# Value products of attention and mLSTM with the probabilities as stationary weights and the row sums as a 33rd column, in a fused decoder layer

**Profiler page.** How to read it: one execution, slowest core, us unless ns; L and a number is a source line. 1 busy time by engine, 2 the same in 40 slices (tenths; PEclk the granted TensorE clock), 3 DMA queues, 4 the chain that set the end, 5 groups by cost and what they waited for, 6 DMA issues and landing times. The chain is left out here.

```text
span 2093.4 us, 35701 instructions
## 1 busy us (share of the span) xinstructions
PE 1867.1 (89%) x11010; PEld 1182.9 (57%) x11011; DVE 1196.3 (57%) x2474; ACT 652.2 (31%) x1358; POOL 694.4 (33%) x754
## 2 busy tenths in 40 slices
PE   3878999999999999999999999998979999999990
PEld 2456565756657576665757566575644444444440
DVE  2557766766776676777667667777442222222225
ACT  1142433425243333423333242433302212221224
POOL 3124133332413323232333324133123444444430
PEclk7789999999999999999999999999979999999995
DMA  7154242334424234441423344242334667666559
GB/s 273 41 120 108 52 119 66 94 93 105 112 49 119 71 89 111 88 118 41 118 71 88 99 101 111 48 99 62 102 105 80 137 164 166 150 121 140 91 78 334
DMA packets 151848, 226.95 MB, mean 108 GB/s; under 512 B 32449, under 2 KB 107201, under 8 KB 149057
## 3 DMA queue, kind: packets, MB, share of 16 engines
q1 hardware_dynamic: 101616, 132.94, 24.6%
q0 software_dynamic: 38336, 92.38, 18.8%
q10 hardware_dynamic: 11792, 0.61, 0.4%
HBM read 94.70 MB, written 48.83 MB: 69 GB/s over the span
## 5 line engine op out<-in xcount | busy, mean ns | idle before, releaser
L1554 PE MATMUL ps<-ug_w,rowsT 128*128 x640 | 293.0, 601 | 7.8 <-SPq L1403 4.5
L1554 PEld LDWEIGHTS ps<-ug_w,rowsT 128*128 128x128 f32 x640 | 122.8, 193 | 163.7 <-issue 163.7
L1443 POOL DMA_INDIRECT sum_rows<-y_sb,pairs x80 | 127.4, 1592 | 248.2 <-DVE y_sb L1521 131.4
L976 DVE RECIPROCAL arden<-ps 128x256 f32<-128x256 f32 x64 | 112.5, 1758 | 138.0 <-PE ps L1300 134.4
L1043 PE MATMUL ps<-wqkv_sb,xT_sb 128*128 128x256 f32 (+1 forms) x512 | 172.8, 491 | 15.5 <-ACT maskr_sb L524 15.5
L1509 DVE SCALAR_TENSOR_TENSOR silu<-tanh,ps 128x256 f32<-128x256 f32 x80 | 33.7, 421 | 251.8 <-ACT tanh L1464 251.8
L948 DVE SCALAR_TENSOR_TENSOR weighted<-ps,decay 128x384 f32<-128x384 f32 x256 | 140.3, 553 | 61.0 <-PE ps L1169 46.2
L931 DVE TENSOR_REDUCE smax<-ps 128x2 f32<-128x512 f32 x256 | 163.9, 682 | 16.9 <-PE ps L1226 16.9
L476 POOL DMA_INDIRECT routed_ids<-pair_w,pos_w x64 | 64.2, 1002 | 323.3 <-DVE pair_w L747 287.7
L641 ACT ACTIVATE probs<-ps 128x1024 f32<-128x1024 f32 x128 | 130.7, 1025 | 111.7 <-PE ps L1277 111.5
L620 ACT ACTIVATE decay<-ps,g_col 128x256 f32<-128x256 f32 x256 | 121.7, 475 | 132.7 <-PE ps L1152 87.2
(11 more groups left out here) (253 smaller groups left out, 3831.3 us busy)
## 6 DMA issues: line engine op xcount, KB each, us to landing
q_stack<-qkT_hi SPq DMA_DIRECT2D x128, 128.0 KB, 3.7
mk_stack<-ctxT_hi SPq DMA_DIRECT2D x128, 128.0 KB, 4.8
mq_stack<-qkT_hi SPq DMA_DIRECT2D x128, 128.0 KB, 2.4
ug_w<-in_expert_ug SPq DMA_DIRECT2D x16, 1024.0 KB, 5.3
xT_sb<-in_xT SPq DMA_DIRECT2D x16, 512.0 KB, 3.4
x_sb<-in_x POOLq DMA_DIRECT2D x16, 512.0 KB, 4.0
ctxT_sb<-in_ctxT POOLq DMA_DIRECT2D x16, 512.0 KB, 3.7
q_stack<-qkT_lo SPq DMA_DIRECT2D x64, 128.0 KB, 4.4
```

The source lines that it names most:

```text
L976: nc.vector.reciprocal(arden[:, :], ps[:, 6 + c % 2, cols]).then_inc(arden_done.sem, 1)
L1443: pool.indirect_dma_start(out=sum_dram, out_offset=bass.IndirectOffsetOnAxis(ap=tables.pairs[:, m, 0:1], axis=0), in_=y_sb[:, m % W, :], i ...
L1554: ins = nc.tensor.matmul(ps[:, 2 + k % 2, :], rowsT[:, k % 2, c, :], ug_w[:, bass.ds(slot, 1), c, :].rearrange("p o n -> p (o n)"), start= ...
```

**Old kernel.**

| what | value |
|---|---|
| median of three runs | 2094.1 us (2091.92 to 2099.4) |
| profiled execution: own time, span | 2094.97 us, 2093.4 us |
| PE (TensorE matmul) busy | 1867.1 us, 89% |
| PEld (weight load, overlaps PE) busy | 1182.9 us, 57% |
| DVE (VectorE) busy | 1196.3 us, 57% |
| ACT (ScalarE) busy | 652.2 us, 31% |
| mean granted TensorE clock | 0.957 of full speed |

**Task.**

```python
# attention: 16 heads of 32, 4 key/value heads
attn = jax.nn.softmax(scores, axis=-1)
out = jnp.einsum('bhst,bthd->bshd', attn, v)

# mLSTM: 16 heads of 32, values are the context
C = qk * D                                   # D: lower-triangular decay matrix
normalizer = jnp.maximum(jnp.abs(C.sum(-1, keepdims=True)), jnp.exp(-max_log_D))
Cn = C / (normalizer + EPS)
h = jnp.einsum('bhst,bhtd->bhsd', Cn, vh)
# then a layernorm of h over each head
```

**Patch.** The roles of the value products are exchanged. The probabilities become the stationary weights, in blocks of 128 keys x 128 queries, and the values are streamed, with a column of ones as the 33rd, so that one product gives values and row sums, token by feature. Attention issues four products a head (two query blocks, two key blocks), mLSTM three (one block is zero). The mLSTM result needs no transpose any more; ScalarE reads it from PSUM in three groups of up to seven heads. The attention result is divided row by row on VectorE and then transposed on TensorE (turn_att) and copied by ScalarE. Bank 6, which held the mLSTM sums, takes the score products of odd heads while attention scores run. The gate product writes 64 instead of 128 output partitions. Some buffers are laid out anew.

```diff
+HX = HD + 1
+HB = 7
...
+        def rows_of(g):
+            hs = slice(HB * g, min(HB * g + HB, H))
+            n = hs.stop - hs.start
+            return hs, ps[:, 4 + g, 0:ST * n * HX].rearrange("p (t h d) -> p t h d", t=ST, d=HX)
+
         def qk2_bank(h):
-            return 3 if h % 2 and not FIRST_S <= h < MAXIMA_AT else 0
+            return 0 if h % 2 == 0 else 6 if FIRST_S <= h < MAXIMA_AT else 3
...
# ScalarE
-                def take_numT(half):
-                    wait(act, av2_pair, y, PAIRS // 2 * (half + 1))
-                    nc.scalar.copy(numT[:, half, :], ps[:, 4 + half, :]).then_inc(numT_done.sem, 1)
...
+                def take_hid(g):
+                    hs, rows = rows_of(g)
+                    wait(act, av2_done, y, hs.stop)
...
+                    nc.scalar.copy(hid[:, :, hs, :], rows[:, :, :, 0:HD])
+                    nc.scalar.activation(mrden[:, :, hs], rows[:, :, :, HD], ACT.Abs).then_inc(hid_done.sem, 1)
...
+                    for half in range(2):
+                        wait(act, attT_ready, b, half + 1)
+                        nc.scalar.copy(attT[:, 2 * half:2 * half + 2, :], ps[:, half, :].rearrange("p (c s) -> p c s", s=S))\
+                            .then_inc(attT_done.sem, 1)
# VectorE
-                def average(c):
-                    wait(dve, av_pair, b, 2 * c + 2)
-                    wait(dve, att_done, b, c)
-                    cols = slice(S * (c // 2), S * (c // 2) + S)
-                    nc.vector.reciprocal(arden[:, :], ps[:, 6 + c % 2, cols]).then_inc(arden_done.sem, 1)
-                    wait(dve, arden_done, b, c + 1)
-                    for lo, sums in ((0, P // 2), (P // 2, 0)):
-                        ins = nc.vector.tensor_tensor(attT[lo:lo + P // 2, c, :], ps[lo:lo + P // 2, 4 + c % 2, cols],
-                                                      arden[sums:sums + P // 2, :], ALU.mult)
-                    ins.then_inc(att_done.sem, 1)
...
+                def average(half):
+                    wait(dve, av_pair, b, PAIRS // 2 * (half + 1))
+                    rows = ps[:, 4 + 2 * half:6 + 2 * half, 0:HALF * HX].rearrange("p t (h d) -> p t h d", d=HX)
+                    nc.vector.reciprocal(arden[:, half, :, :], rows[:, :, :, HD]).then_inc(arden_done.sem, 1)
+                    wait(dve, arden_done, b, half + 1)
+                    wait(dve, attT_ready, b, 0)
+                    cols = slice(D // 2 * half, D // 2 * half + D // 2)
+                    nc.vector.tensor_tensor(att_rows[:, :, cols].rearrange("p t (h d) -> p t h d", d=HD), rows[:, :, :, 0:HD],
+                                            bcast(arden[:, half, :, :], [P, ST, HALF, HD]), ALU.mult).then_inc(att_done.sem, 1)
# TensorE: mLSTM
-                    elif qk2_bank(h) == qk2_bank(h - 1):
-                        wait(pe, weighted_done, y, h)
...
-                def av2(i):
-                    wait(pe, weighted_done, y, 2 * i + 2)
...
-                    for t, cols, part in ((0, slice(0, S), slice(0, S)), (1, slice(P, S), slice(S, 384))):
-                        for j in range(2):
-                            h, lo = 2 * i + j, 64 * (i % 2) + HD * j
-                            col = S * (i // 2 % 2)
-                            nc.tensor.matmul(ps[lo:lo + HD, 4 + i // 4, col + cols.start:col + cols.stop], ctx_sb[:, t, h, :],
-                                             weighted[:, h % 4, part], start=t == 0, stop=t == 1)
-                        for j in range(2):
-                            h, lo = 2 * i + j, 64 * (1 - i % 2) + HD * j
-                            ins = nc.tensor.matmul(ps[lo:lo + HD, 6, cols], one_col[:, i // 2, :], weighted[:, h % 4, part],
-                                                   start=t == 0 and i < 2, stop=t == 1 and i >= PAIRS - 2)
-                    ins.then_inc(av2_pair.sem, 1)
-
-                def turn_num(half):
...
-                def turn_den():
...
+                def av2(h):
+                    wait(pe, weighted_done, y, h + 1)
...
+                    hs, rows = rows_of(h // HB)
+                    for t, q, lo in ((0, 0, 0), (0, 1, P), (1, 1, S)):
+                        ins = nc.tensor.matmul(rows[:, q, h - hs.start, :], weighted[:, h % 4, lo:lo + P], ctx_sb[:, t, h, :],
+                                               start=t == 0, stop=t == q)
+                    ins.then_inc(av2_done.sem, 1)
...
-                        if h % 2 and h >= 3:
-                            av2(h // 2 - 1)
-                        if h == FIRST_NUM + 1:
-                            turn_num(0)
-                    av2(PAIRS - 1)
+                        if h >= 2:
+                            av2(h - 2)
+                    av2(H - 2)
+                    av2(H - 1)
# TensorE: attention
-                    c, cols = i // 2, slice(S * (i // 4), S * (i // 4) + S)
-                    for t in range(ST):
-                        for weights, bank, lo in ((v_sb[:, t, c, :], 4 + c % 2, P // 2 * (i % 2)),
-                                                  (ones_k[:, :], 6 + c % 2, P // 2 * (1 - i % 2))):
-                            for j in range(2):
-                                ins = nc.tensor.matmul(ps[lo + HD * j:lo + HD * j + HD, bank, cols], weights,
-                                                       probs[:, i % 2, j, t, :], start=t == 0, stop=t == ST - 1)
+                    for j in range(2):
+                        h = 2 * i + j
+                        cols = slice(HX * (h % HALF), HX * (h % HALF) + HX)
+                        for q in range(ST):
+                            for t in range(ST):
+                                ins = nc.tensor.matmul(ps[:, 4 + 2 * half + q, cols], probs[:, i % 2, j, t, P * q:P * q + P],
+                                                       v_sb[:, t, h // GQ, :], start=t == 0, stop=t == ST - 1)
                     ins.then_inc(av_pair.sem, 1)
+
+                def turn_att(half):
+                    wait(pe, att_done, b, half + 1)
+                    wait(pe, p_done, b, PAIRS - 1)
+                    for c in (2 * half, 2 * half + 1):
+                        for t in range(ST):
+                            ins = nc.tensor.transpose(ps[:, half, S * (c % 2) + P * t:S * (c % 2) + P * t + P],
+                                                      att_rows[:, t, P * c:P * c + P], id_sb[:, :])
+                    ins.then_inc(attT_ready.sem, 1)
...
-                    if y is not None:
-                        turn_den()
-                        turn_num(1)
                     for i in range(PAIRS):
                         av(i)
                         if i + 2 < PAIRS:
                             t_mm(i + 2)
+                    turn_att(0)
                 if w is not None:
                     down(0)
+                if b is not None:
+                    turn_att(1)
+                if w is not None:
                     down(1)
```

More of the change, by code:

```diff
@@ L112, in decoder_layer @@
                         pairs_in=[sem(f"pairs_in{q}") for q in range(W)], base_out=Signal(sem("base_out"), 16), base_last=sem("base_last"), ready=sem("tables_ready"),
-                        free_at=Signal(sem("av2_pair"), PAIRS), down_read=Signal(sem("base_done"), ST),
+                        free_at=Signal(sem("av2_done"), H), down_read=Signal(sem("base_done"), ST),
                         all_added=[sem(f"ey_added{s}") for s in range(2)])
@@ L137, in attention_and_mlstm @@
         wo_sb = sb("wo_sb", [P, KC, D])
-        gw_hi = sb("gw_hi", [P, 2 * KC, P], F32R)
-        gw_lo = sb("gw_lo", [P, 2 * KC, P], F32R)
+        gw_hi = sb("gw_hi", [P, 2 * KC, 2 * GR], F32R)
+        gw_lo = sb("gw_lo", [P, 2 * KC, 2 * GR], F32R)
         q_stack = sb("q_stack", [98, H, S], F32R)
@@ L164, in attention_and_mlstm @@
         x_sb = sb("x_sb", [P, ST, D])
-        qk_sb = sb("qk_sb", [P, ST, QKH, HD])
-        v_sb = sb("v_sb", [P, ST, KV, HD])
+        v_sb = sb("v_sb", [P, ST, KV, HX])
         qkT_hi = sb("qkT_hi", [P, KC + 1, S], F32R)
@@ L172, in attention_and_mlstm @@
         probs = sb("probs", [P, 2, 2, ST, S])
-        arden = sb("arden", [P, S])
-        mask_sb = arden[:, 0:P]
+        arden = sb("arden", [P, 2, ST, HALF])
+        att_rows = sb("att_rows", [P, ST, D])
+        mask_sb = sb("mask_sb", [P, P])
         ones_k = sb("ones_k", [P, HD])
@@ L185, in attention_and_mlstm @@
         ctxT_lo = sb("ctxT_lo", [P, KC, S], F32R)
-        ctx_sb = sb("ctx_sb", [P, ST, H, HD])
+        ctx_raw = sb("ctx_raw", [P, ST, H, HD])
+        ctx_sb = sb("ctx_sb", [P, ST, H, HX])
         cmean = sb("cmean", [P, ST * H])
@@ L197, in attention_and_mlstm @@
         lo_sign = sb("lo_sign", [GR, 1])
-        one_col = sb("one_col", [P, GQ, HD])
         g_col = sb("g_col", [P, ST, H])
@@ L202, in attention_and_mlstm @@
         weighted = sb("weighted", [P, 4, 384])
-        denT = sb("denT", [P, S])
         mrden = sb("mrden", [P, ST, H])
-        hid = sb("hid", [P, ST, H, HD])
```

(154 more changed lines are left out.)

1 line of the change is left out of this document (removed).

**Forecast.** The prediction took TensorE, 89% busy, to bound the kernel where the change acts. Attention's 5.7 and mLSTM's 1.5 us a batch, times 16, gave 115 us on 2094, so 2209, stated as 2208 us, range 2155 to 2245.

**After the run.** Slower: a run takes 24.0% more time than it did.

The kernel became much slower: 2599.87 us against 2098.31 us for the kernel before on the same chip (medians of 8 runs each), a ratio of 1.2403 with a 95% interval of 1.2385 to 1.2421. That is +501.6 us where +114 were forecast.

A forecast was written before the change was run, and what follows sets the result against it.

The forecast's parts named there:

- eight router products: Router: eight FP32 products, each with new 128x128 weights, 16 columns wide, take 1.71 us; taken as an attention pair's price.
- +5.7 us a batch: Attention value products: a pair of heads grows by 0.71 us from 1.00 us, with nothing to hide it.
- +1.5 us a batch: mLSTM value products: what is left of +3.9 us a batch after 2.4 us counted as hidden.
- 3.9 of added work: mLSTM value products: a pair goes from 0.79 us to six products, 1.28 us, +3.9 us a batch.
- 2.4 hidden: mLSTM: hidden by odd heads' separate bank (VectorE waits 2.9 us a batch) and TensorE's 1.4 us idle for the maxima's transfer.
- +7.2 forecast: Whole batch: attention's +5.7 us and mLSTM's +1.5 us together, taken for 16 batches.
- The way to a faster kernel: Both value products: 33-column products hide weight loads twice as well as the router's; about 2072 us, chance of faster 0.04.

**Why the prediction was wrong.**

**Main cause.** The kernel lost 501.6 us, and 440 of them to TensorE's granted clock. With 33 columns on every 128x128 block of weights the clock stands at 0.50 for some 68 us of each batch of 123 us. With the same products, the same weight loads and up to four times the columns (called the wide kernel here) it stays at 1.00, and the kernel takes 2160.1 us instead of 2599.9; the same loads of attention take 195 ns in the mean instead of 332. The forecast took the price of the value products from eight router products at full clock and had no term for the clock; that is the step that failed. A pair of attention heads was to take 1.71 us and took 3.27. Why the chip lowers the clock for such a stream no run here shows.

**How the step came about.** The router's eight products of 16 columns, 1.71 us, are a burst between wide products at full clock. The price itself was right at full clock: three mLSTM products of 33 columns took 0.59 us (forecast 0.64), and an attention pair took 1.80 us with 33 columns, in the kernel with mLSTM's products alone widened, just before its clock fell. With 132 columns the same pair took 1.81 us and those after it 1.72 (forecast 1.71). But a short burst does not show what the clock does when such products make up most of the work of a stage. Eight of them then took 3.27 us, and with them every other product of these stages slowed: four score products of attention took 0.99 us a pair, against 0.56 in the wide kernel.

**Idle time is not what lowered the clock.** TensorE was busy for 64.27 of the 64.70 us at 0.50. Ahead of the fall stands one wait of 0.71 us; the kernel before and the wide kernel have waits of 0.52 and 0.59 us at the same place and keep 1.00. Further on, where attention begins, TensorE is busy for only 1.74 of 4.00 us in the kernel before (872 to 876 us) and 2.24 of 4.00 in the wide kernel (820 to 824 us), and the clock stays at 1.00. In "TensorE: Matmul & The Clock Gate", part 1, the Trainium skill says that the gate follows how busy TensorE has been, and its section "Why this matters for your kernels" names idle gaps as what takes the full clock away mid-kernel. The trace here shows the two levels it names, but not the cause: the clock fell in an engine that the profile calls busy.

**Attention: +5.7 us a batch forecast.** Measured at full clock: +5.6. From the first transposed scores to the shared expert's down projection the wide kernel took 19.86 us (821.10 to 840.96), the kernel before 14.26 us (875.99 to 890.25). That the sums agree so closely is partly luck. The value products of a pair did grow by 0.72 us (1.72 against 1.00), but the score products between them took 0.56 us instead of 0.67 to 0.88, so that the eight pairs took 17.39 us instead of 12.41 (823.13 to 840.52; 877.84 to 890.25), +5.0. The other 0.6 are the transposes of the attention result behind them (0.44 us) and 0.2 us more ahead of the first pair.

**mLSTM: +1.5 us a batch forecast, from 3.9 of added work less 2.4 hidden.** At full clock the stage did not grow: from the routing ranks to the first transposed scores the wide kernel took 26.94 us (794.16 to 821.10), the kernel before 27.35 (848.64 to 875.99). The hidden part was about right, and the added work was too large: TensorE's idle time in the stage shrank by 2.1 us (from 4.27 to 2.22), and its busy time grew by 1.6 us (from 23.08 to 24.72), in part because four of the transposes of the result left the stage. These are the windows of the stage, the kernel before and the wide kernel (stretch, us, then busy time and count of PE, PEld, DVE, ACT, POOL; then granted clock, DMA share, GB/s):

```profile
848.64:875.99 27.35, 23.08 (x228) 16.34 (x227) 21.13 (x52) 12.66 (x35) 4.70 (x5) 1.00 0.03 5
794.16:821.10 26.94, 24.72 (x192) 23.24 (x192) 21.91 (x55) 12.43 (x37) 4.17 (x5) 1.00 0.03 5
```

The reason given for the hiding, that a separate bank for odd heads spares VectorE's wait for score products, is wrong: with the old bank put back the wide kernel took 2159.95 us instead of 2160.11, and VectorE's wait was 27.9 us where it is 27.5 with the separate bank and was 46.2 before the change. What remains of the change in this stage is mainly the order, value products after every head instead of after every pair, and no transposes of the result; which of the two hides the work was not run alone and stays open.

**The sum at full clock.** The batch period went from 90.41 us (758.23 to 848.64) to 95.03 us (794.16 to 889.19) in the wide kernel, +4.6 instead of the +7.2 forecast. Over thirteen batches the mean period went from 91.56 us (211.55 to 1401.84) to 95.69 (219.38 to 1463.35), +4.1. So the wide kernel came to 2160 us, 61 above the kernel before and below the 2180 to 2250 us that were expected of it; that lies in the range forecast for the change, 2155 to 2245 us, near its lower end. With the clock at half in its stages the period of the changed kernel is 123.2 us (1009.80 to 1133.03). The way to a faster kernel that the forecast named, weight loads hidden twice as well, did not show: at full clock three products took 0.59 us with 33 columns and with 132, so it was not the columns that set the pace, and the weight loads were under way for nearly all of the attention stage (18.85 of 19.86 us).

The periods and the spans of the kernel before are read from these lines of the timelines, the kernel before and the kernel after:

```profile
758.23 0.39 PE L1083 MATMUL ps<-biased,ones_k 128*128 128x32 f32 x2
...
848.64 0.39 PE L1083 MATMUL ps<-biased,ones_k 128*128 128x32 f32 x2
...
875.99 1.21 PE L1277 MATMUL ps<-q_stack,k_stack 98*128 98x256 f32 x8 [1.51 <-DMA q_stack<-m_lo]
...
877.84 0.41 PE L1300 MATMUL ps<-probs,v_sb 128*32 128x256 f32 x2
...
890.25 7.13 PE L1311 MATMUL ps<-sd_sb,hT 128*128 128x512 f32 x16
```

```profile
1009.80 0.39 PE L1072 MATMUL ps<-biased,ones_k 128*128 128x32 f32 x2
...
1133.03 0.39 PE L1072 MATMUL ps<-biased,ones_k 128*128 128x32 f32 x2
```

**What to carry to other kernels.**

Exchanging the operands of a product so that few columns pass many fresh weights cost twice here: each FP32 product took 0.2 us at full clock, whether 33 or 132 columns passed, and in the stages made up of such products the granted clock was halved for all of TensorE's work around them. A price read from a short burst at full clock did not hold for a stage that consists of such products. When a kernel slows beyond its sum, read the granted clock by windows first; streaming the same columns several times past weights that are loaded anyway is a quick test whether the clock is the cause, and here it gave back 440 us.

**What the runs showed of the hardware that was not expected.**

- The granted clock was 0.50 while TensorE was busy 64.27 of 64.70 us. It went back to 1.00 in the down projection that follows, products of 512 columns on 128x128 weights.
- More streamed columns made the kernel faster: up to 132 instead of 33 in each value product, 2160.1 instead of 2599.9 us, at an unchanged 0.59 us for three products at full clock.
- The effect is local: with attention's products wide the clock was 1.00 in attention and 0.50 in mLSTM (2358.2 us), with mLSTM's wide the other way round (2407.7 us).
